# Local attention scores laid out by token: heads in two PSUM banks, query norm as the exp's scale

## The diff under test

A step's scores now use both banks: one head of each pair per bank, with the two query blocks of 64 on the partition halves, so that a partition is a token and a column group a head's keys. The mask is laid out to match and is added by two matmuls of 192 columns in place of one of 384. A partition being a token, the inverse norm of the queries is a number per partition: it is left out of the rotated queries (GpSimd multiplies only the k units, every second one), and given to the exp as its scale; the negated maximum is multiplied by it first, in a new small VectorE operation (nms). The q units are transposed once the add (rot0) is done. The scores of a step wait for all exps of the step before, as there is no second pair of banks.

```diff
@@ -98,7 +98,7 @@
         ident = sb("ident", [P, P])
         shift = sb("shift", [P, 2, P])
-        mask_b = sb("mask_b", [P, 2, 4, KEYS], dtype=BF16)
+        mask_b = sb("mask_b", [P, 2, 2, KEYS], dtype=BF16)
         ident_b = sb("ident_b", [P, P], dtype=BF16)
         eps = sb("eps", [P, 1])
...
@@ -107,8 +107,13 @@
         rstd = sb("rstd", [P, TILES])
 
-        bank = [ctx.enter_context(nc.psum_tensor(f"bank{i}", [P, 512], F32)) for i in range(8)]
-        Q0, Q1, TB, S0, S1, PB, OB, YB = bank
+        def banks(name, n):
+            return ctx.enter_context(nc.psum_tensor(name, [P, n * 512], F32))
+
+        Q0, Q1, TB, PB, OB, YB = (banks(name, 1) for name in ("Q0", "Q1", "TB", "PB", "OB", "YB"))
+        SB = banks("SB", 2)
+        S0, S1 = SB[:, 0:512], SB[:, 512:1024]
+        SH = SB[:, :].rearrange("p (h n) -> p h n", h=2)
 
 
...
@@ -677,22 +683,23 @@
                     pool.tensor_copy(xin[:, :, :], x).then_inc(S["xin"], 16)
 
-                def rotate(n, c):
+                def rotate(n, t, c):
 
                     pool.wait_ge(S["rope"], n + 1)
                     pool.tensor_tensor(rot[:, c, :], rot[:, c, :], t2[:, c % 2, :], ALU.add).then_inc(S["rot0"], 1)
-                    pool.wait_ge(S["rsq"], n + 1)
-                    pool.wait_ge(S["rot0"], n + 1)
-                    r = rot[:, c, :].rearrange("p (h e) -> p h e", e=HD)
-                    pool.tensor_tensor(r, r, inv[:, c, :].unsqueeze(2).to_broadcast([P, 8, HD]),
-                                       ALU.mult).then_inc(S["rot"], 1)
+                    if c % 2:
+                        pool.wait_ge(S["rsq"], n + 1)
+                        pool.wait_ge(S["rot0"], n + 1)
+                        r = rot[:, c, :].rearrange("p (h e) -> p h e", e=HD)
+                        pool.tensor_tensor(r, r, inv[:, t % 2, c, :].unsqueeze(2).to_broadcast([P, 8, HD]),
+                                           ALU.mult).then_inc(S["rot"], 2)
 
                 def body(it, first=False, last=False, tail=False):
...
                         t, c = divmod(k, 4)
                         if not tail and not (last and k > 12):
-                            rotate(base + 3 + k, (k + 3) % 4)
+                            rotate(base + 3 + k, (k + 3) // 4, (k + 3) % 4)
                         if not tail:
                             pool.wait_ge(S["rec"], base + k + 1)
...
@@ -756,39 +763,39 @@
 
                 def transpose_unit(n, c):
-                    pe.wait_ge(S["rot"], n + 1)
+                    pe.wait_ge(S["rot" if c % 2 else "rot0"], n + 1)
                     for j in range(4):
                         last = pe.transpose(TB[:, j * P:(j + 1) * P], rot[:, c, j * P:(j + 1) * P], ident[:, :])
...
                 def scores(base, t, c):
 
-                    pe.matmul((S0, S1)[c % 2][:, 0:4 * KEYS], ident_b[:, :], mask_b[:, min(t, 1), :, :],
-                              start=True, stop=False)
+                    for h in range(2):
+                        pe.matmul(SH[:, h, 0:2 * KEYS], ident_b[:, :], mask_b[:, min(t, 1), :, :],
+                                  start=True, stop=False)
                     for j in range(2):
                         pair = 2 * c + j
-                        for qb in range(2):
-                            unit = 2 * j + qb
-                            for h in range(2):
-                                rows = slice(64 * h, 64 * h + 64)
+                        for h in range(2):
+                            rows = slice(64 * h, 64 * h + 64)
+                            for qb in range(2):
                                 at = t * P + qb * QB
-                                last = pe.matmul((S0, S1)[c % 2][rows, unit * KEYS:(unit + 1) * KEYS],
+                                last = pe.matmul(SH[64 * qb:64 * qb + 64, h, j * KEYS:(j + 1) * KEYS],
                                                  qT[rows, t % 2, pair, qb * QB:(qb + 1) * QB],
                                                  kT[rows, pair, at:at + KEYS], start=False,
-                                                 stop=(unit == 3))
+                                                 stop=(j == 1))
                     last.then_inc(S["sim"], 1)
 
...
                         pair = 2 * c + j
                         for qb in range(2):
-                            unit = 2 * j + qb
                             for h in range(2):
+                                unit = 2 * h + j
                                 rows = slice(64 * h, 64 * h + 64)
                                 lo = (2 * pair + h) * HD
                                 last = pe.matmul(OB[rows, j * P + qb * QB:j * P + (qb + 1) * QB],
                                                  v[:, t % 2, qb, lo:lo + HD],
-                                                 prT[:, ring, unit * P + 64 * h:unit * P + 64 * h + 64],
+                                                 prT[:, ring, unit * P + 64 * qb:unit * P + 64 * qb + 64],
                                                  start=True, stop=True)
                     last.then_inc(S["av"], 1)
...
@@ -807,7 +814,6 @@
 
                             pe.wait_ge(S["tev"], base + 4 * t + 2 * (c // 2) + 2)
-                            at_least(pe, S["exp"], 4 * (base + k - 1))
                         if front:
                             if c == 0 and t == 0:
...
@@ -819,6 +825,7 @@
                             project(n, tt, c, parity, xsT)
                         if not tail:
+                            at_least(pe, S["exp"], 4 * (base + k))
                             scores(base, t, c)
                         if not tail and not (last and k > 13):
...
@@ -955,12 +962,12 @@
                     nc.scalar.copy(v[:, ring, qb, half * 512:(half + 1) * 512], Q1[0:KEYS, :]).then_inc(S["vev"], 1)
 
-                def rsqrt(n, c):
+                def rsqrt(n, t, c):
 
                     act.wait_ge(S["ss"], n + 1)
                     nc.scalar.activation(lg[:, c, :], ssc[:, c, :], ACT.Ln, scale=NORM_SCALE).then_inc(S["lg"], 1)
                     act.wait_ge(S["lg"], n + 1)
-                    nc.scalar.activation(inv[:, c, :], lg[:, c, :], ACT.Exp, bias=log_scale[:, :],
+                    nc.scalar.activation(inv[:, t % 2, c, :], lg[:, c, :], ACT.Exp, bias=log_scale[:, :],
                                          scale=-0.5).then_inc(S["rsq"], 1)
 
...
@@ -977,14 +984,17 @@
                             raw_copy(n, c)
                         if not tail and not (last and k > 12):
-                            rsqrt(n - 1, (k + 3) % 4)
+                            rsqrt(n - 1, (k + 3) // 4, (k + 3) % 4)
                         if not tail:
-                            act.wait_ge(S["max"], base + k + 1)
+                            act.wait_ge(S["nms"], base + k + 1)
                             at_least(act, S["pt"], base + k - 1)
                             for unit in range(4):
+                                h, j = divmod(unit, 2)
+                                head = 4 * (c % 2) + 2 * j + h
                                 nc.scalar.activation(pr[:, k % 2, unit, :],
-                                                     (S0, S1)[k % 2][:, unit * KEYS:(unit + 1) * KEYS], ACT.Exp,
-                                                     bias=nm[:, k % 2, unit:unit + 1], scale=1.0,
+                                                     SH[:, h, j * KEYS:(j + 1) * KEYS], ACT.Exp,
+                                                     bias=nms[:, k % 2, unit:unit + 1],
+                                                     scale=inv[:, t % 2, 2 * (c // 2), head:head + 1],
                                                      accum_out=sums_b[:, k % 2, unit:unit + 1]
                                                      ).then_inc(S["exp"], 1)
...
@@ -1116,9 +1126,16 @@
                             dve.wait_ge(S["sim"], base + k + 1)
                             at_least(dve, S["exp"], 4 * (base + k - 1))
-                            dve.tensor_reduce(nm[:, k % 2, :],
-                                              (S0, S1)[k % 2][:, 0:4 * KEYS].rearrange("p (u j) -> p u j", j=KEYS),
+                            dve.tensor_reduce(nm[:, k % 2, :].rearrange("p (h j) -> p h j", h=2),
+                                              SH[:, :, 0:2 * KEYS].rearrange("p h (j n) -> p h j n", n=KEYS),
                                               AX_X, ALU.max, negate=True).then_inc(S["max"], 1)
+                            dve.wait_ge(S["max"], base + k + 1)
+                            dve.wait_ge(S["rsq"], base + 4 * t + 2 * (c // 2) + 1)
+                            at = 4 * (c % 2)
+                            q_inv = inv[:, t % 2, 2 * (c // 2), at:at + 4].rearrange("p (j h) -> p h j", h=2)
+                            dve.tensor_tensor(nms[:, k % 2, :].rearrange("p (h j) -> p h j", h=2),
+                                              nm[:, k % 2, :].rearrange("p (h j) -> p h j", h=2), q_inv,
```

(20 more changed lines are left out.)

## The program it belongs to

```python
def attn_layer(x, Wqkv, qs, ksc, Wo):
    q, k, v = split_heads(x @ Wqkv)
    q = l2norm(q) * qs                       # a norm per token and head
    k = l2norm(k) * ksc
    q = q * cos * scale + rotate_half(q) * sin * scale
    k = k * cos / scale + rotate_half(k) * sin / scale
    sim = jnp.einsum('bhwie,bhwje->bhwij', bq, bk2) * QK_SCALE   # local windows
    sim = jnp.where(mask, -jnp.finfo(sim.dtype).max, sim)
    out = jnp.einsum('bhwij,bhwje->bhwie', jax.nn.softmax(sim, -1), bv2)
    return out @ Wo
```

## Where the time went without the edit

| | |
|---|---|
| Device time, median of 3 runs | 5658.64 us (5654.71 to 5660.15) |
| Profiled execution, first to last instruction (span) | 5651.1 us |
| TensorE busy (matmuls) | 5280.4 us, 93% |
| VectorE busy | 4971.0 us, 88% |
| ScalarE busy | 3854.1 us, 68% |
| GpSimd busy | 3197.9 us, 57% |
| Mean granted TensorE clock | 0.981 |

### One profiled run, no edit

One profiled execution on the slowest core, in us unless ns is written; L12 is line 12 of the kernel. 1 busy time (PEld: TensorE's weight loads), 2 busy tenths in 40 slices (PEclk: granted clock), 3 DMA queues, 4 the chain that ended last, 5 costly groups with the idle time before them and its releaser, 6 DMA issues. The chain is left out here.

```text
span 5651.1 us, 141475 instructions
## 1 busy us (share of the span) xinstructions
PE 5280.4 (93%) x46304; PEld 3793.8 (67%) x46304; DVE 4971.0 (88%) x9617; ACT 3854.1 (68%) x12690; POOL 3197.9 (57%) x2987
## 2 busy tenths in 40 slices
PE   8999999979999999999999999999999999999997
PEld 5666666656676666676667666676667676666765
DVE  7888888879989899998989998989889898989897
ACT  3444444457777777777777777777777777777775
POOL 5555555545556555555655555655555555655553
PEclk9999999999999999999999999999999999999998
DMA  1000000000000000000000000000000000000000
GB/s 44 3 3 2 2 2 2 2 18 3 5 3 5 3 12 5 3 5 3 12 3 5 3 5 11 5 3 5 5 11 5 3 5 3 3 9 5 3 3 31
DMA packets 13812, 37.61 MB, mean 7 GB/s; under 512 B 1632, under 2 KB 8416, under 8 KB 12896
## 3 DMA queue, kind: packets, MB, share of 16 engines
q1 hardware_dynamic: 13280, 29.63, 1.6%
HBM read 25.43 MB, written 4.19 MB: 5 GB/s over the span
## 5 line engine op out<-in xcount | busy, mean ns | idle before, releaser
L687 POOL TENSOR_TENSOR rot<-rot,inv 128x512 f32<-128x512 f32 x768 | 829.6, 1080 | 885.4 <-ACT inv L963 871.8
L698 POOL TENSOR_TENSOR pr<-pr,rs 128x384 f32<-128x384 f32 x768 | 635.6, 828 | 933.9 <-DVE rs L1128 933.9
L985 ACT ACTIVATE pr<-bank,nm 128x96 f32<-128x96 f32 x3072 | 1004.9, 339 | 62.7 <-DVE nm L1119 60.7
L683 POOL TENSOR_TENSOR rot<-rot,t 128x512 f32<-128x512 f32 x768 | 1021.1, 1330 | 5.8 <-DVE t L1087 5.8
L1085 DVE TENSOR_TENSOR rot<-raw,tab 128x512 f32<-128x512 f32 x768 | 859.6, 1119 | 130.7 <-ACT raw L949 130.7
L742 PE MATMUL bank<-whi,xs_hi 128*128 (+3 forms) x1536 | 815.3, 531 | 151.6 <-issue 94.8
L398 ACT ACTIVATE probsA<-bank,nmx 128x512 f32<-128x512 f32 x512 | 352.7, 689 | 614.5 <-DVE nmx L522 601.4
L775 PE MATMUL bank<-kT,qT 64*64 64x96 f32 x12288 | 695.2, 254 | 0.0
L949 ACT COPY raw<-bank 128x512 f32<-128x512 f32 x768 | 454.3, 592 | 296.9 <-PE bank L744 296.3
L1087 DVE TENSOR_TENSOR t<-raw,tab 128x512 f32<-128x512 f32 x768 | 655.4, 853 | 0.0
L775 PEld LDWEIGHTS bank<-kT,qT 64*64 64x64 f32 x12288 | 546.8, 136 | 137.6 <-issue 137.6
(11 more groups left out here) (125 smaller groups left out, 11483.6 us busy)
## 6 DMA issues: line engine op xcount, KB each, us to landing
stage<-in_next SPq DMA_DIRECT2D x47, 224.0 KB, 2.6
fw<-in_fw SPq DMA_DIRECT2D x6, 537.0 KB, 3.8
wo<-in_wo SPq DMA_DIRECT2D x6, 512.0 KB, 4.6
x_scratch<-x1s SPq DMA_DIRECT2D x8, 256.0 KB, 2.0
kT<-x_scratch SPq DMA_DIRECT2D x1, 2048.0 KB, 8.6
X<-in_x SPq DMA_DIRECT2D x1, 1792.0 KB, 13.2
w<-in_w SPq DMA_DIRECT2D x1, 1536.0 KB, 9.4
out<-X SPq DMA_DIRECT2D x1, 1536.0 KB, 5.1
```

The costliest lines, as they stand in the source:

```text
L683: pool.tensor_tensor(rot[:, c, :], rot[:, c, :], t2[:, c % 2, :], ALU.add).then_inc(S["rot0"], 1)
L687: pool.tensor_tensor(r, r, inv[:, c, :].unsqueeze(2).to_broadcast([P, 8, HD]), ALU.mult).then_inc(S["rot"], 1)
L698: pool.tensor_tensor(pr[:, k % 2, :, :], pr[:, k % 2, :, :], rs[:, k % 2, :].unsqueeze(2).to_broadcast([P, 4, KEYS]), ALU.mult).then_inc(S ...
L985: nc.scalar.activation(pr[:, k % 2, unit, :], (S0, S1)[k % 2][:, unit * KEYS:(unit + 1) * KEYS], ACT.Exp, bias=nm[:, k % 2, unit:unit + 1] ...
```

## A guess before measuring

VectorE was taken to set the pace, TensorE a near second. The multiply's 219 us less 127 us for nms left about 90 us gained; 50 us from scores offset 50 us of waits: 5570 us, range 5460 to 5720.

## Measured

About level: a run takes 0.34% more time than it did.

| | before | after |
|---|---|---|
| Device time, median of 7 runs | 5658.33 us | 5675.06 us |
| Lowest to highest | 5644.83 to 5666.17 | 5671.24 to 5676.89 |
| Ratio, 95% interval | | 1.0034 (1.0025 to 1.0044) |
| Span of the profiled execution | 5651.1 us | 5674.7 us |

A forecast was written before the change was run, and what follows sets the result against it.

The forecast's parts named there:

- query multiply gone: GpSimd's norm multiply leaves every second step; the rope multiply beside it regains 0.57 us, 384 times: 219 us gained.
- scores in two banks, on four array quarters, with the wait: TensorE's score matmuls: 50 us gained by a shorter span, 50 us allowed for scores waiting on the previous step's exps.
- nms: Small VectorE multiply between the maximum and the exps in each of 768 steps, at 0.165 us: 127 us lost.
- What bounds the kernel: In the looped part VectorE sets the pace, TensorE is a near second, and GpSimd matters through VectorE.
- The first failed step: The exps on ScalarE: the prediction's sum held no price for their scale read per partition.
- The second failed step: VectorE's rope multiply: the 0.57 us lost beside GpSimd's query multiply was counted 384 times as gain, 219 us.
- the shorter span: A step's 16 score matmuls on TensorE, 0.88 us, lose 0.2 us, counting in one step in three: 50 us gained.
- The way to slower that I named: One bank pair chains scores, maximum, nms and exps; TensorE waiting 0.3 us every step costs 230 us: about 5800 us.

## Afterwards

### Why the prediction was wrong

The prediction was 5570 us, 90 us faster, with 5460 to 5720 as its range; the kernel took 5675.06 us, inside the range and slower by 0.34% (1.0025 to 1.0044). The direction was wrong, and the main cause of the measured outcome is that three changes nearly cancel: taking the query multiply away is worth 101 us, and the nms multiply (74 us) and the exp's scale read per partition (58 us) take it back. The sum by the runs, each as a share of the kernel before:

| part | predicted | measured | ratio to the kernel before, and between which kernels |
|---|---|---|---|
| query multiply gone | -219 us | -101 us | the kernel before without that multiply: 0.9821 (0.9799 to 0.9842) |
| scores in two banks, on four array quarters, with the wait | -50 and +50 us | -11 us, not told from nothing | the changed kernel without nms and with a constant scale, 0.9802 (0.9785 to 0.9818), less 0.9821 |
| nms | +127 us | +74 us | the changed kernel with a constant scale, nms left in, 0.9932 (0.9916 to 0.9949), less 0.9802 |
| scale read per partition | not in the sum | +58 us | the changed kernel, 1.0034, less 0.9932 |
| sum | -90 us | +20 us | measured as a whole: +19 us |

The kernels with the multiply or the scale taken out leave the query norm out of the result. The terms add up by the order in which they were put in; in another order they have other sizes, as is shown below. Two steps of the prediction failed far enough to turn the sign, each alone: the exp's scale had no price (with a constant scale the changed kernel is faster, ratio 0.9932), and the multiply's gain was put at 219 us and not 101 (with 219 in its place the measured sum would be some 98 us faster, an estimate).

**What bounds the kernel** was right: in the plain steps VectorE goes through its operations back to back, and the GpSimd multiply (1.04 us) that ran beside the rope multiply stretched it from 0.68 to 1.26 us. With the multiply gone a plain odd step (7, 9, 11, 13) is 0.57 to 0.59 us shorter, where 0.57 was forecast. In the kernel before and the changed one, a rope multiply that started behind a GpSimd operation ended 0.55 us after it, and a VectorE operation of four or eight columns 0.01 to 0.03 us after it, where no further GpSimd operation followed at once. On this, the Trainium skill, "SBUF — State Buffer", section "SBUF: two separate sides", says that VectorE and GpSimd share one pair of ports as a lock that the one that starts first holds for its whole instruction, where VectorE's operation has two inputs in SBUF or is in a 2-port mode. The traces agree for the two-input rope multiply and nms: neither ended before the GpSimd operation did.

**The first failed step: the price of the exp's scale was left out.** I counted "given to the exp as its scale" as free. The 3072 exps rose from 339 to 427 ns on average, in the changed kernel and in the kernel before with only a column of ones as scale, and fell back to 338 ns with a constant. The Trainium skill, "ScalarE: Activation LUTs", section "What ACT_TABLE_LOAD costs", puts an operand with a value for each partition at about 93 ns; the traces agree, with 88 ns. Four exps a step make 0.35 us more of ScalarE in every step.

**What this costs depends on how much room there is.** In the kernel before, the same longer exp, its scale read from a column of ones, cost 6 us (ratio 1.0011, 1.0002 to 1.0021): in the plain odd steps VectorE ended later than the exps, and nothing showed. With the query multiply gone it cost 74 us (ratio 0.9951 against 0.9821): there the longer exps end together with the second rope multiply, and the reciprocal waits for their sums. Of the 0.35 us, 0.12 us show in every plain odd step and 0.26 us in step 10, where the kernel before shows 0.00 and 0.05; step 3 shows 0.36 us in both.

**Part of the distance from 6 to 74 us goes with TensorE's clock.** The clock is at its upper level (2.4 GHz) most of the time and at its lower one (1.2 GHz) for short stretches. In the kernel before these fall in steps 15 and 0, around the second feed-forward product, and step 15 is longer with them. The rows for one step 15 at the upper level, the fifteen steps behind it, and the next step 15 (stretch, length, busy us of PE, PEld, DVE, ACT, POOL; clock, DMA share, GB/s):

```profile
3128.47:3136.93 8.46, 6.52 (x69) 5.29 (x68) 4.78 (x11) 4.28 (x16) 3.15 (x4) 1.00 0.01 4
3136.93:3219.09 82.16, 78.92 (x799) 57.77 (x798) 78.36 (x144) 64.60 (x220) 50.54 (x48) 1.00 0.01 4
3219.09:3229.09 10.00, 8.04 (x69) 6.25 (x68) 4.79 (x11) 4.28 (x16) 3.92 (x5) 0.83 0.01 3
```

In the fifteen steps ahead of that fall TensorE had been busy 78.92 of 82.16 us. Of 46 iterations 34 had the low clock in step 15, and their median for it is 9.82 us, against 8.50 us in the other 12. With a column of ones as scale most executions of the kernel before were granted 0.985 or 0.986 and not 0.979 to 0.982, which goes with a smaller price of the operand; the one granted 0.982 took 5676.90 us, where the kernel before took 5645 to 5653 us at that clock. Without the multiply it went the other way, 22 of 46 iterations with the low clock in step 15 without the operand and 39 with it. In steps 1 to 14, which the low clock hardly touched in these kernels (the kernel before with and without the multiply, each with and without the operand), the operand costs 22 us before the gain and 61 us after it, each by one profiled execution of either kernel. So the operand's price does rise with the very gain that the change brings, nearly to three times; that the medians lie further apart, 6 against 74 us, goes with the clock. Why the low clock comes more or less often, the runs don't show.

**The second failed step: the multiply's gain was sized twice too large** (219 against 101 us). I took 0.57 us for 384 steps, the eight odd ones of each iteration. With only the multiply gone it shows in full in the steps 7, 9, 11 and 13, mostly in step 1 and not at all in step 3, while step 5 gets 0.54 us longer (0.29 us of it come back in step 6), step 12 0.27 us and step 15 0.25 us: 1.89 us in an iteration of 16 steps, not 4.6. In step 5 the collision only moved: GpSimd, free earlier, starts its add just ahead of VectorE's 128x8 operation, which then takes 1.22 us on average and not 0.70. What paces steps 3, 12 and 15 stays open.

**nms was sized too high** (127 against 74 us). An operation took 0.233 us on average, more than the 0.165 us I took, but it shows in the plain odd steps (0.20 us each), in step 0 (0.27 us) and step 12 (0.09 us), and not in the other even steps, where the first rope multiply waits for GpSimd's multiply either way. The mean is made of two sizes: 0.16 us in most steps, and 0.77 and 0.67 us on average in steps 0 and 5, where nms meets that multiply. One such step 0 (start us, duration us, changed kernel):

```profile
3054.09 1.05 POOL L694 TENSOR_TENSOR rot<-rot,inv 128x512 f32<-128x512 f32 x1 [3.61 <-ACT inv L970]
...
3054.26 0.89 DVE L1136 TENSOR_TENSOR nms<-nm,inv 128x4 f32<-128x4 f32 x1
...
3055.26 0.43 ACT L994 ACTIVATE pr<-SB,nms,inv 128x96 f32<-128x96 f32 x1 [1.31 <-PE PB L859]
```

**The scores.** I put 0.2 us on the shorter span; it was 0.32 us: the 16 score matmuls of a step span 0.56 us where they spanned 0.88, and the two mask matmuls 0.34 us, as the one did.

```profile
3027.23 0.34 PE L774 MATMUL SB<-mask_b,ident_b 128*128 128x192 bf16 x2
...
3027.50 0.56 PE L782 MATMUL SB<-kT,qT 64*64 64x96 f32 x16
```

It shows in step 15 alone: 0.61 us less than with the old layout on average, both without the multiply, the operand and nms. In the iterations with the clock at its upper level there the medians are 8.28 us (10 iterations) and 9.13 us (24), 0.85 us apart, more than the span's 0.32 us, so the span isn't all of it; what else is stays open. Steps 0 and 11 give 0.36 us back, so that 11 us are left, less than the runs resolve. The forecast had the shorter span and the wait cancel as well; here only their sum was measured. In the changed kernel itself step 15 is 1.04 us shorter than in the kernel before, but at the upper level of the clock the medians are 8.10 and 8.50 us: most of the 1.04 us is that the low clock falls in step 15 in 10 iterations instead of 34. It falls in steps 4, 5 and 10 as well there, and these take no longer for it, so a lower mean clock (0.963 to 0.978) costs the changed kernel nothing that its runs show: they took 5671 to 5677 us at all of these values.

**The way to slower that I named was not the one.** I feared that the wait for the exps of the step before closes a chain on TensorE, at 5800 us. That wait alone, put into the kernel before, took 5660.29 us, ratio 1.0010 (0.9999 to 1.0022). In the changed kernel TensorE waits more for the exps (from 1200 to 5600 us: total us, times, longest):

```profile
PEld SB L774 <- ACT pr L994: 341.4, 439, 2.5
...
PE SB L774 <- ACT pr L994: 160.0, 167, 2.1
```

What of these waits is on the path stays open: the new layout was not run without the wait. The two together come to -11 us once the operand and nms are out, so they don't make the kernel slower there; whether each is small, or a larger gain and a larger loss cancel, is not shown.

### What to carry to other kernels

Price every operand that turns from a constant into a value for each partition, on each instruction that reads it: here 88 ns on each of 3072 exps; with the small multiply that feeds it, it took 132 us, more than the 101 us that the multiply saved. When an engine gets faster in a step, ask which engine comes next and by how much: in the steps that the low clock hardly touched, the longer exp cost 22 us before the gain and 61 us after it, so costs measured on the old kernel don't hold for the new one. Compare the granted clock as well as the times before a small difference is given to a cause: 6 us between two medians hid a cost of some 25. And the time that a collision takes is not the time that its removal gives: the engine set free starts its next operation earlier, and may meet another one.

### What the runs showed that I had not expected

An exp of 128x96 takes 338 or 339 ns with a constant scale and 426 or 427 ns with one value for each partition, in all eight kernels profiled. 16 score matmuls of 64x64 span 0.56 us when they go to four quarters of the array and two banks, and 0.88 us in two diagonal quarters and one bank; quarters and banks changed together, so which of them does it stays open. An operation of eight columns on VectorE can take from 0.17 to 1.25 us, by whether a GpSimd operation has started ahead of it. And two kernels can have the low clock in different steps: in step 15 it goes with 1.3 us more (8.50 to 9.82 us in the kernel before), in steps 4, 5 and 10 of the changed kernel with nothing.
